# The order in which on-chip tiles are allocated in a four-layer adaptive FFN kernel

## What was changed

The `sb(...)` calls are put in another order, and nothing else is. The hidden, turned, windows, `gatedT`, `midT_split`, band, `lora_out`, `ones`, `piece_raw`, `piece_hi`/`piece_lo`, residual, rows, `conv_with_context` and `merge_pack` tiles now come first, from the start of the partition; all widths in that list are multiples of 32 values, so each of them starts at a multiple of 128 bytes. The six packs and the small tiles come behind them. Widths, types, instructions, waits and transfers are as before.

```diff
         psum = ctx.enter_context(nc.psum_tensor("psum", [P, 8, 512], F32))
 
 
+        hid = {part: sb(f"hidden_{part}", [P, HID_SLOTS, ROWS], F32R) for part in ("hi", "lo")}
+        act2 = hi_lo("turned", [P, S * ROWS])
+        win = hi_lo("windows", [P, B, P + 2])
+        gatedT = sb("gatedT", [P, ROWS], F32R)
+        midS = sb("midT_split", [P, ROWS], F32R)
+        band = hi_lo("band", [P, 2, SHIFTS, P])
+        low2 = hi_lo("lora_out", [P, LORA_W])
+        ones_r = sb("ones", [P, P], F32R)
+        raw = sb("piece_raw", [P, RAW_SLOTS, S, D])
+        piece_all = {part: [sb(f"piece_{part}{n}", [P, S * (WIDE2 if n == W2 else D)], F32R)
+                            for n in range(SPLIT_SLOTS)] for part in ("hi", "lo")}
+        res = sb("residual", [P, B, S, C])
+        rows_all = sb("rows", [P, T * WIDE2])
+        conv_pre = sb("conv_with_context", [P, 2, NB, P])
+        merge = sb("merge_pack", [P, MERGE_W])
+
         first = sb("first_pack", [P, FIRST_W])
         mixp = sb("mix_pack", [P, MIXP_W])
         later = sb("later_pack", [P, LATER_W])
...
-        merge = sb("merge_pack", [P, MERGE_W])
         conv = merge[:, 0:S * ROWS].rearrange("p (j r) -> p j r", j=S)
-        conv_pre = sb("conv_with_context", [P, 2, NB, P])
-        band = hi_lo("band", [P, 2, SHIFTS, P])
-        low2 = hi_lo("lora_out", [P, LORA_W])
-        ones_r = sb("ones", [P, P], F32R)
...
-        rows_all = sb("rows", [P, T * WIDE2])
...
-        res = sb("residual", [P, B, S, C])
-        act2 = hi_lo("turned", [P, S * ROWS])
-        win = hi_lo("windows", [P, B, P + 2])
-
-        raw = sb("piece_raw", [P, RAW_SLOTS, S, D])
-        piece_all = {part: [sb(f"piece_{part}{n}", [P, S * (WIDE2 if n == W2 else D)], F32R)
-                            for n in range(SPLIT_SLOTS)] for part in ("hi", "lo")}
...
-        gatedT = sb("gatedT", [P, ROWS], F32R)
...
-        midS = sb("midT_split", [P, ROWS], F32R)
...
-        hid = {part: sb(f"hidden_{part}", [P, HID_SLOTS, ROWS], F32R) for part in ("hi", "lo")}
```

## The program it belongs to

```python
x = x + L0_ffn(L0_cond(x, cond))   # agg_w = softmax(mlp(cond)) mixes 8 32x32 matrices; out = agg_w @ x + agg_b
                                   # ffn: x @ W.T + bias + sum_e w_e * (x @ A_e.T) @ Bf_e.T      (W 512x512)
x = x + L1_ffn(L1_cond(x, cond))   # grouped conv, 9 taps, + context; ffn: top-2 of 4 rank-16 adapters
x = x + L2_ffn(L2_cond(x, cond))   # as layer 0's cond; ffn: x @ weight.T + bias + one of 3 rank-16 adapters
x = x + L3_ffn(L3_cond(x, cond))   # conv as layer 1; ffn: gelu(x @ inter_w + inter_b) @ output_w + output_b
                                   # inter_w 512x2048, output_w 2048x512
```

## Where the time went without the edit

| | before |
|---|---|
| median of 3 runs | 180.44 us |
| the profiled execution's time | 180.45 us |
| its span, slowest core (all: 177.8 to 178.7) | 178.7 us |
| TensorE matmuls busy | 173.1 us (97%), 959 recorded |
| TensorE weight loads busy | 145.7 us (82%) |
| VectorE / ScalarE / GpSimd busy | 71.7 / 69.3 / 59.9 us |
| granted TensorE clock, all cores | 1.00 |
| TensorE's waits: ones, rows, windows_hi | 1.0, 0.7, 0.3 us |
| read from HBM, 28.4% of the DMA engines' time on the main queue | 15.64 MB |

### One profiled run, no edit

One profiled execution on the slowest core, in us unless ns is written; L12 is line 12 of the kernel. 1 busy time (PEld: TensorE's weight loads), 2 busy tenths in 40 slices (PEclk: granted clock), 3 DMA queues, 4 the chain that ended last, 5 costly groups with the idle time before them and its releaser, 6 DMA issues.

```text
span 178.7 us, 2420 instructions; the slowest of 8 cores (177.8 to 178.7 us)
## 1 busy us (share of the span) xinstructions
PE 173.1 (97%) x959; PEld 145.7 (82%) x959; DVE 71.7 (40%) x150; ACT 69.3 (39%) x129; POOL 59.9 (34%) x56
## 2 busy tenths in 40 slices
PE   7999999999999998999999999999999999999992
PEld 7844999888899987988997888888888888888881
DVE  0477677983674566776408101111011110111133
ACT  3313753366544522222495225272252722022200
POOL 2000029999330370000099408337082370000000
PEclk9999999999999999999999999999999999999999
DMA  5999986060600006000007340420700000000014
GB/s 160 246 297 351 310 282 213 9 204 31 205 33 2 0 15 224 0 0 0 0 6 220 94 156 0 123 116 0 235 0 0 4 0 0 0 0 0 0 59 176
DMA packets 4106, 16.83 MB, mean 94 GB/s; under 512 B 512, under 2 KB 1280, under 8 KB 2816
## 3 DMA queue, kind: packets, MB, share of 16 engines
q1 hardware_dynamic: 3744, 16.30, 28.4%
q10 hardware_dynamic: 352, 0.40, 0.6%
HBM read 15.64 MB, written 1.05 MB: 93 GB/s over the span
## 4 chain that ended last, share of the span: by engine, by line
PE 93%; DVE 3%; ACT 2%; issue 1%; DVEq 0%; POOL 0%; ACTq 0%; POOLq 0%
PE psum L451 89%; PE psum L569 2%; DVE residual L1036 2%; PE psum L550 2%; ACT rows L891 1%; ACT h L776 1%; ACT windows_hi L825 0%; DVE rows L1200 0%; ACT aggb_spread L797 0%; PE psum L618 0%; DVE conv_with_context L1146 0%; ACT midT_split L895 0%; DVEq L118 0%; DVE conv_with_context L1143 0%; POOL ones L398 0%
## 5 line engine op out<-in xcount | busy, mean ns | idle before, releaser
L416 POOL TENSOR_TENSOR piece_lo<-piece_raw,piece_hi 128x512 fp32r<-128x512 f32 x36 | 48.1, 1365 | 58.8 <-ACT piece_hi L837 48.9
L1195 DVE TENSOR_TENSOR hidden_lo<-scratch,hidden_hi 128x512 fp32r<-128x512 f32 x16 | 12.7, 794 | 67.3 <-ACT hidden_hi L931 67.3
L926 ACT ACTIVATE scratch<-psum,later_pack 128x512 f32<-128x512 f32 x16 | 11.0, 688 | 46.3 <-PE psum L451 46.3
L451 PE MATMUL psum<-hidden_hi,piece_hi 128*128 128x512 f32 x64 | 25.3, 395 | 0.0
L451 PE MATMUL psum<-hidden_lo,piece_hi 128*128 128x512 f32 x64 | 25.2, 394 | 0.0
L451 PE MATMUL psum<-hidden_hi,piece_lo 128*128 128x512 f32 x64 | 25.2, 394 | 0.0
L451 PE MATMUL psum<-turned_hi,piece_hi 128*128 128x512 f32 (+1 forms) x104 | 23.2, 345 | 0.0
L451 PE MATMUL psum<-turned_hi,piece_lo 128*128 128x512 f32 (+1 forms) x104 | 22.8, 342 | 0.0
L451 PE MATMUL psum<-turned_lo,piece_hi 128*128 128x512 f32 (+1 forms) x104 | 22.7, 340 | 0.0
L837 ACT CAST piece_hi<-piece_raw 128x512 fp32r<-128x512 f32 x36 | 19.9, 619 | 2.0 <-DMA piece_raw<-in_pieces 2.0
L451 PEld LDWEIGHTS psum<-turned_hi,piece_lo 128*128 128x128 f32 x104 | 17.1, 189 | 2.4
(11 more groups left out here) (144 smaller groups left out, 237.6 us busy)
## 6 DMA issues: line engine op xcount, KB each, us to landing
piece_raw<-in_pieces SPq DMA_DIRECT2D x9, 1024.0 KB, 5.3
merge_pack<-in_merge SPq DMA_DIRECT2D x2, 512.0 KB, 5.9
rows<-in_xr SPq DMA_DIRECT2D x1, 1024.0 KB, 10.9
piece_raw<-in_w SPq DMA_DIRECT2D x2, 512.0 KB, 12.0
residual<-in_x SPq DMA_DIRECT2D x2, 512.0 KB, 13.6
lora_pack<-in_lora SPq DMA_DIRECT2D x1, 512.0 KB, 17.7
out<-rows SPq DMA_DIRECT2D x2, 256.0 KB, 2.1
bands<-in_bands SPq DMA_DIRECT2D x1, 384.0 KB, 14.7
```

The costliest lines, as they stand in the source:

```text
L416: last = nc.gpsimd.tensor_tensor(part["lo"], raw[:, n % RAW_SLOTS, q], part["hi"].bitcast(F32), ALU.subtract)
L451: return nc.tensor.matmul(dst, lhsT, rhs, start=start, stop=stop)
L926: nc.scalar.activation(hidden[:, f % 2], up_ps(f), ACT.Gelu_apprx_tanh, bias=later[:, LATER["interb"]][:, f:f + 1]).then_inc(gelu, 1)
L1195: nc.vector.tensor_tensor(hid["lo"][:, slot], hidden[:, f % 2], hid["hi"][:, slot].bitcast(F32), ALU.subtract).then_inc(hid_lo, 1)
```

## Expected

The prediction took TensorE to bound the kernel, busy for 173.1 of 178.7 us. Its sum was 180.4 us less 0 to 1 us for the hidden tiles; it predicted 180.1 us, range 174.0 to 181.3 us.

## Timing with the edit

Change in run time: -0.88%.

The changed kernel takes 178.84 us (median, 178.67 to 179.01) against 180.44 us before. The ratio is 0.9912, with a 95% interval of 0.9901 to 0.9923: 1.6 us faster. One of the five runs of the kernel before took 200.51 us and is left out of the ratio. In the profiled execution the slowest core's span is 177.0 us instead of 178.7, and all eight cores share it (176.2 to 177.0, before 177.8 to 178.7). TensorE is busy for 171.6 us instead of 173.1, with the same 959 matmuls; its weight loads take 146.2 us instead of 145.7, and the other engines' busy times move by 0.2 us or less.

What follows compares the result with a forecast made beforehand.

Steps and rivals of the forecast that it cites:

- only a closer spacing of matmuls can pay: TensorE, busy 173.1 of 178.7 us at full clock: the change pays only if the same matmuls run closer together.
- The 13 ns above the bare columns: Each TensorE product takes about 14 (512 columns) or 13 ns (280) over its bare columns; a fixed cost the addresses don't touch.
- the 280-column operand: Sign against line fetches: rows of 2,240 bytes, 17.5 lines of 128, yet pairs of successive k still take 0.26 us.
- the windows, which lie across lines and pay little: Sign against line fetches: windows read in four stretches off any line take 240 ns, just 12 over the contiguous 512.
- the way to 171.6 us: Rival: the 13 ns are line fetches and go, saving 5.3 and 3.5 us; chance of faster by over 2% 0.29.
- the price of changing weights: What the forecast took the 13 ns per TensorE product for: a cost of changing weights, untouched by start addresses.
- 0 to 1 us for the hidden tiles: The sum's only gain: 0 to 1 us off 180.4, the 1 us being what the hidden tiles might give.

## Afterwards

### Why the prediction was right, and what it mis-sized

The forecast was 180.1 us with 174.0 to 181.3 us as its range and a 67% chance of a change within 2%. The kernel took 178.84 us instead of 180.44, ratio 0.9912 [0.9901, 0.9923]: in the range, within 2%, on the side that was forecast. What made the gain was not among the mechanisms that the forecast named, so that the time fell into the range was in part luck.

**The main cause.** In the last layer a 512-column fp32r product streams one tile, the moving operand, through the array against weights from another tile. Streams of such products run at 227 ns each when both tiles start at the same distance past a multiple of 128 bytes, and slower, mostly at 233 ns, when they don't. Before, the `hidden` tiles started 32 bytes past a multiple of 128 and the weights' tiles 96 past; the new order put both at 0. So 192 products gained 6.7 ns each, 1.3 us, and the `turned` products that follow hidden ones gained 0.02 us each time, about 0.3 us in all: a block of twelve turned and twelve hidden products went from 5.54 to 5.44 us. The proof: with the order of before and 64 unused bytes ahead of the hidden tiles, so that they too start at 96 past, the kernel took 178.95 us, ratio 0.9917 [0.9903, 0.9932]. That is the whole gain, with none of the hidden, turned and weights' tiles at a multiple of 128. And with the new order but the weights' tiles 32 bytes further, it took 181.03 us, and both kinds of 512-column products came at 233 ns.

| hidden / turned / weights' start, bytes past a multiple of 128 | hidden, 512 columns | one block | kernel |
|---|---|---|---|
| 32 / 96 / 96 (before) | 233 ns | 5.54 us | 180.44 us |
| 0 / 96 / 96 | 234 ns | 5.56 us | 180.85 us |
| 96 / 96 / 96 | 227 ns | 5.44 us | 178.95 us |
| 32 / 96 / 96, hidden at the front | 230 ns, turned 231 | 5.53 us | 180.26 us |
| 0 / 0 / 0 (after) | 227 ns | 5.44 us | 178.84 us |
| 32 / 0 / 0 | 234 ns | 5.54 us | 180.32 us |
| 0 / 0 / 32 | 233 ns, turned too | 5.60 us | 181.03 us |

Distances of 32, 64 and 96 bytes between moving operand and weights all cost about the same in a block; only 0 is free. Two things stay open. Wherever the starts of this table agree modulo 128 they agree modulo 256 as well, so it isn't shown that 128 is the step that counts. And with the hidden tiles alone moved to the front, at the same starts modulo 128 as before, the loss fell on hidden and turned products alike, and in the last 24 products, all hidden, the pace was 229 ns instead of 233: the starts modulo 128 say whether there is a loss, but not how large it is for one product.

**TensorE bounds the kernel, so only a closer spacing of matmuls can pay: right.** Its busy time fell by 1.5 us (173.1 to 171.6), the span by 1.7, and no wait moved.

**The 13 ns above the bare columns are no fetch across a line, and stay: right.** With the hidden, turned and weights' tiles all at multiples of 128 bytes, 512 columns still take 227 ns, 13 above the 213 of 2.4 GHz, and 256 columns still 120. The forecast drew this from two things: the 280-column operand, whose successive rows start half a line apart at the same pace, and the windows, which lie across lines and pay little. Both held, and the way to 171.6 us, on which all 13 or 14 ns of every product would have gone, was not there. (Its sum counts about 380 products of 512 columns; the trace has 360 in the last layer, which would make it 171.9 us.) That the 13 ns are the price of changing weights was only argued; no run tried it.

**The addresses don't touch the cost of a product, bar 0 to 1 us for the hidden tiles: the term that was mis-sized.** It was 1.6 us. The trace before already had it: hidden products 233 ns apart beside turned ones at 227, with equal widths, no waits and a constant granted clock of 1.00. 192 times that difference, 6.7 ns, is 1.3 us. The forecast named the right tiles but put its centre, 180.1 us, at a fifth of the gain, since it took only the tile's own start against a line for the cause. What counts is its start against its weights' start.

The Trainium skill, in "TensorE: Matmul & The Clock Gate", section "Back-to-back issue gap", gives N / 2.4 + 2.5 ns for an isolated product at the full clock, by which 512 columns would take an estimated 216 ns, and about 131 ns for a product of 512 columns in a stream that loads new weights for each. This trace agrees with neither for its fp32r products with new weights each time: 227 ns at best, 233 with mismatched starts, and the measurement decides. In "SBUF — State Buffer", section "A bandwidth-pool intuition that's wrong (but worth ruling out)", it tells of a second, independent read port for weight loads. The runs here qualify that: with the weights' tiles alone moved by 32 bytes, 512-column products came 6.7 ns later (233 ns instead of 227), so the two starts together set the pace. Whether the two reads collide, and where, no run shows.

### What to carry to other kernels

Where TensorE is the bound and streams 512-column fp32r products with new weights for each, look at the starts of the moving and the weights' tiles against each other, modulo 128 bytes (in the runs here equal starts were equal modulo 256 too); equal starts gave 3% on such products here, and 64 unused bytes did the work of a whole new order. Multiples of 128 for everything are a simple way to get equal starts, but no aim in themselves. When two groups of products of one shape have different distances between starts, with no wait and no clock change between them, take the difference times their count as a term of the sum: it is something that the layout may give back.

### What the runs showed that was not expected

- The place of the hidden tiles in the partition (16,544 or 214,688), at the same starts modulo 128, hardly moved the total, 5.53 and 5.54 us a block and 180.26 and 180.44 us, but it moved the loss: twelve hidden products took 2.77 us instead of 2.80, and twelve turned ones 2.77 instead of 2.74.
- The mismatch of 32 bytes that cost 512-column products 6.7 ns made 256-column ones with the same tiles faster: 118 instead of 120 ns. So moving the weights' tiles by 32 bytes cost 2.2 us: 2.4 for 360 products of 512 columns, less about 0.2 for 144 of 256 columns.
- With the low part of the hidden tiles alone moved by 32 bytes, so that one hidden product in three has a mismatch modulo 128, half of the gain was gone: 179.58 us, and 5.49 us a block between 5.44 and 5.54. How the cost is shared between neighbouring products is open.
